# Routing instructions of a mixture-of-experts layer moved between the gates of the first three shared batches

## The edit

The first choice's four instructions come after the gates of the first half instead of before them. The rest of the routing is cut into pieces of two to four instructions, which now reach into batch 2, with the steps of the shared batches between the pieces. On TensorE the down projection of batch 0 and the first half of batch 2 come before the three counting matmuls, instead of after them. Batches 2 and 3 are written out, and the loops begin one pair later. No instruction is added or left out.

```diff
--- before.py
+++ after.py
@@ -1428,13 +1428,17 @@
             shared.gate_up(pe, 0, 0, h, True)
         for h in range(2):
             shared.gate_up(pe, 1, 1, h, False)
+        shared.down(pe, 0, 0, True)
+        shared.gate_up(pe, 2, 0, 0, False)
         pe.wait_ge(masks_ready, 1)
         pe.wait_ge(step, COUNTS_READY)
         for m, rows in enumerate((total_bf, upto, picked)):
             last = nc.tensor.matmul(bank[0][:, 0:NT * NEXP], masks[:, m, :], rows[:, :], start=(m == 0), stop=(m == 2))
         last.then_inc(counted, 1)
-        shared.down(pe, 0, 0, True)
-        with pe.Fori(1, B // 2) as pair:
+        shared.gate_up(pe, 2, 0, 1, False)
+        shared.down(pe, 1, 1, False)
+        shared.pe_turn(pe, 3, 1)
+        with pe.Fori(2, B // 2) as pair:
             for q in range(2):
                 shared.pe_turn(pe, pair * 2 + q, q)
 
@@ -1487,39 +1491,46 @@
         shared.x_low(dve, 1, 1)
         dve.wait_ge(loaded, 48)
         chain(v.tensor_reduce(best[0][:, :], prob[:, :, :], AX.X, ALU.max))
+        shared.gated(dve, 0, 0)
         first_of_best(0, prob)
-        shared.gated(dve, 0, 0)
+        shared.hidden_low(dve, 0, 0, 0)
+        shared.gated(dve, 0, 1)
         chain(v.scalar_tensor_tensor(place[:, :, :], onehot[0][:, :, :], -2.0, prob[:, :, :], ALU.mult, ALU.add))
         chain(v.tensor_reduce(best[1][:, :], place[:, :, :], AX.X, ALU.max))
-        shared.hidden_low(dve, 0, 0, 0)
+        shared.hidden_low(dve, 0, 0, 1)
+        shared.x_low(dve, 2, 0)
         first_of_best(1, place)
-        shared.gated(dve, 0, 1)
+        shared.gated(dve, 1, 0)
         dve.wait_ge(fixed, 2)
         chain(v.tensor_tensor(by_tile(picked[:, :]), onehot[0][:, :, :], onehot[1][:, :, :], ALU.add))
         chain(v.tensor_tensor_scan(cum[:, :], restart[:, :], picked[:, :], 0.0, ALU.mult, ALU.add))
+        shared.hidden_low(dve, 1, 1, 0)
         chain(v.tensor_tensor(upto[:, :], cum[:, :], picked[:, :], ALU.subtract))
         chain(v.tensor_copy(by_expert(total_bf[:, :]), by_expert(cum[:, :])[:, :, NT - 1:NT].broadcast_to([P, NEXP, NT])))
         assert done == COUNTS_READY
-        shared.hidden_low(dve, 0, 0, 1)
-        shared.x_low(dve, 2, 0)
-        shared.gated(dve, 1, 0)
+        shared.gated(dve, 1, 1)
         chain(v.tensor_copy(row_dest, over_experts(dest0[:, :])))
         chain(v.tensor_tensor(total[:, :], best[0][:, :], best[1][:, :], ALU.add))
         chain(v.tensor_scalar(total[:, :], total[:, :], 1e-20, None, ALU.add))
         chain(v.reciprocal(top[:, :], total[:, :]))
+        shared.hidden_low(dve, 1, 1, 1)
+        shared.add(dve, 0)
+        shared.x_low(dve, 3, 1)
         chain(v.tensor_tensor(weight[:, :, :], prob[:, :, :], over_experts(top[:, :]), ALU.mult))
-        shared.hidden_low(dve, 1, 1, 0)
+        shared.gated(dve, 2, 0)
         dve.wait_ge(counted, 1)
         chain(v.tensor_scalar(keep[:, :, :], by_tile(bank[0][:, 0:NT * NEXP]), float(CAP), None, ALU.is_lt))
         chain(v.tensor_tensor(place[:, :, :], by_tile(bank[0][:, 0:NT * NEXP]), over_tiles(per_expert[:, 0, :]), ALU.add))
+        shared.hidden_low(dve, 2, 0, 0)
         chain(v.tensor_tensor(place[:, :, :], place[:, :, :], keep[:, :, :], ALU.mult))
         chain(v.tensor_tensor(row_weight, weight[:, :, :], keep[:, :, :], ALU.mult))
+        shared.gated(dve, 2, 1)
         slots_of(0)
-        shared.gated(dve, 1, 1)
+        shared.hidden_low(dve, 2, 0, 1)
+        shared.add(dve, 1)
         slots_of(1)
-        shared.hidden_low(dve, 1, 1, 1)
-        shared.add(dve, 0)
-        with dve.Fori(1, B // 2 - 1) as pair:
+        shared.dve_turn(dve, 3, 1)
+        with dve.Fori(2, B // 2 - 1) as pair:
             for q in range(2):
                 shared.dve_turn(dve, pair * 2 + q, q)
         shared.dve_turn(dve, B - 2, 0)
```

## The program it belongs to

```python
x = hidden_states.reshape(-1, H)                      # 4096 tokens of 256
logits = x @ gate_w.T
scores = softmax(logits, axis=-1)
topk_w, topk_idx = top_k(scores, 2)
topk_w = topk_w / (topk_w.sum(-1, keepdims=True) + 1e-20)
capacity = ceil(1.25 * N * 2 / 8)                     # 1280
one_hot = one_hot(topk_idx.reshape(-1), 8)
pos = cumsum(one_hot, axis=0) - 1
keep = pos_of_the_token_in_its_expert < capacity
...
y = sum over the two kept experts of weight * down(silu(gate(x)) * up(x))
sh = silu(x @ ws_gate.T) * (x @ ws_up.T) @ ws_down.T
return y + sh
```

## The kernel as it stood

| | before |
|---|---|
| time, median of 3 runs (lowest to highest) | 949.62 us (945.22 to 949.7) |
| the profiled execution's own time, and its span | 949.92 us, 948.0 us |
| TensorE busy over the span | 885.1 us (93%) |
| VectorE busy over the span | 632.0 us (67%) |
| ScalarE, GpSimd busy | 424.2 us, 337.9 us |
| 597 to 612 us: TensorE, VectorE busy | 13.87 us, 13.45 us of 15 |
| 612 to 620 us: TensorE, VectorE busy | 5.74 us, 7.52 us of 8 |
| 640 to 660 us: TensorE, VectorE busy | 20.00 us, 12.49 us of 20 |
| first slots known, first send starts | 618.65 us, 619.66 us |
| first gate and up matmuls of the routed experts | 744.40 us |

### Profiler output for the unedited kernel

How to read it: one execution, slowest core, us unless ns; L and a number is a source line. 1 busy time by engine, 2 the same in 40 slices (tenths; PEclk the granted TensorE clock), 3 DMA queues, 4 the chain that set the end, 5 groups by cost and what they waited for, 6 DMA issues and landing times. The chain is left out here.

```text
span 948.0 us, 25350 instructions
## 1 busy us (share of the span) xinstructions
PE 885.1 (93%) x9203; PEld 788.2 (83%) x9203; DVE 632.0 (67%) x1886; ACT 424.2 (45%) x1011; POOL 337.9 (36%) x352
## 2 busy tenths in 40 slices
PE   1678999999989999999999999989999999999994
PEld 1556777777778888888888887889999999999994
DVE  5537878788744777777777665876666566666662
ACT  2354665666433334444443432333333355555552
POOL 4104344433430001000100100067783156666675
PEclk8898999999999999999999999999999999999997
DMA  5389300000120000100010000233432567777654
GB/s 153 89 263 415 160 22 22 22 22 11 34 78 2 25 25 25 37 32 22 22 44 12 14 25 13 89 105 128 144 110 52 121 126 138 130 139 140 98 82 49
DMA packets 77967, 76.87 MB, mean 81 GB/s; under 512 B 20539, under 2 KB 74063, under 8 KB 76623
## 3 DMA queue, kind: packets, MB, share of 16 engines
q1 hardware_dynamic: 62692, 58.14, 20.9%
q0 software_dynamic: 14592, 17.33, 10.1%
q10 hardware_dynamic: 618, 0.54, 0.4%
HBM read 34.94 MB, written 38.93 MB: 78 GB/s over the span
## 5 line engine op out<-in xcount | busy, mean ns | idle before, releaser
L1601 POOL DMA_INDIRECT out<-tok,slot_beside x80 | 125.7, 1571 | 97.3 <-ACT tok L1702 52.8
L1090 PEld LDWEIGHTS bank<-blend_hi,a_part 128*128 128x128 f16 x3072 | 102.2, 96 | 36.9 <-DVE blend_hi L879 28.7
L981 ACT ACTIVATE state<-bank 128x32 f32<-128x32 f32 x256 | 50.5, 197 | 166.4 <-PE bank L1090 164.1
L1090 PE MATMUL bank<-blend_hi,a_part 128*128 128x16 f16 x3072 | 116.3, 170 | 0.5 <-DVE blend_hi L879 0.4
L879 DVE TENSOR_TENSOR blend_hi<-gate,state 128x32 f16<-128x32 f32 x256 | 49.2, 192 | 73.2 <-ACT state L981 71.5
L796 POOL TENSOR_SCALAR ve_in<-mv_in 128x2 f32<-128x2 f32 x16 | 3.5, 217 | 223.3 <-DVE mv_in L838 223.3
L1448 POOL DMA_INDIRECT dispatched<-tok,slot_rank x64 | 66.4, 1038 | 43.1 <-DVE slot_rank L1477 23.9
L1090 PE MATMUL bank<-blend_lo,a_part 128*128 128x16 f16 x1024 | 63.9, 171 | 0.0
L882 DVE TENSOR_TENSOR blend_lo<-blend,blend_hi 128x32 f16<-128x32 f32 x256 | 49.1, 192 | 8.9
L338 POOL TENSOR_TENSOR ctx_sq<-tok 128x512 f32 (+1 forms) x16 | 16.6, 1039 | 104.2 <-DVE sums_all L527 78.9
L603 PE MATMUL bank<-fwd,xn 128*128 128x256 f32 x128 | 33.5, 409 | 21.5 <-DVE xn L456 21.5
(11 more groups left out here) (295 smaller groups left out, 2815.0 us busy)
## 6 DMA issues: line engine op xcount, KB each, us to landing
dispatched<-zeros SPq DMA_DIRECT2D x10, 1088.0 KB, 16.8
tok<-dispatched SPq DMA_DIRECT2D x40, 256.0 KB
resid<-in_x SPq DMA_DIRECT2D x16, 256.0 KB, 2.8
tok<-in_ctx_t SPq DMA_DIRECT2D x2, 2048.0 KB, 11.6
x_after_attention<-resid SPq DMA_DIRECT2D x16, 256.0 KB, 2.1
resid<-x_after_attention SPq DMA_DIRECT2D x16, 256.0 KB, 2.8
tok<-xf SPq DMA_DIRECT2D x16, 256.0 KB, 2.5
out<-resid SPq DMA_DIRECT2D x64, 64.0 KB
```

What stands on the lines that cost most here:

```text
L981: nc.scalar.activation(state[q][:, :, t, :], acc[q][:, :, t, :], ACT.Tanh, scale=1.0 / (A_UP * UP)).then_inc(tanh_done, 1)
L1090: last = nc.tensor.matmul(acc[q][:, m, t, :], a_part[i][:, k, m * P:(m + 1) * P], operand[:, k, :], start=False, stop=False, skip_group_ch ...
L1601: nc.gpsimd.indirect_dma_start(out=rows_out, out_offset=bass.IndirectOffsetOnAxis(beside[:, j, k, 1:2].bitcast(U32), 0), in_=yo[j % ECH][: ...
```

## Timing with the edit

Run time stayed within half a per cent, down by 0.33%.

The changed kernel took 943.99 us (median of 20 runs, 942.78 to 947.46), the kernel before 947.11 us (20 runs on the same chip, 945.22 to 949.7). The ratio is 0.9967 (95% interval 0.9958 to 0.9977): 3.1 us less, with 2.2 to 4.0 as interval. The profiled execution took 944.87 us, with a span of 943.1 us.

The account below looks back on a forecast made before the run. VectorE was taken to bound the kernel until about 620 us of the shared experts, TensorE from there on. Gains of 2.7 and 1.7 less 0.5, about 3.9 us, led to 946 us, range 943 to 949.5.

Parts of the forecast that it names:

- step of 2.7 us for the earlier start: Gates of batch 1's second half: 4.5 us of routing leaves, 1.8 us enters, so TensorE resumes 2.7 us earlier.
- TensorE's remaining waits: TensorE's waits for VectorE's gates after the change, claimed to be pieces of about 0.5, 0.3 and 1 us.
- step of 1.7 us for the clock: Second half of batch 2, slow after the 2.40 us wait: most of about 1.7 us lost to the clock returns.
- allowance of 0.5 us for waits in batches 2 and 3: Batches 2 and 3: the postponed 4.5 us of routing must fit there and may cost waits of 0.5 us.
- The first choice, counted as 1.8 us given away: Four instructions, run while VectorE had nothing else, now come after the first gates: 4 x 0.45 = 1.8 us.
- The step that the late slots do no harm: Slots and dispatch come some 9 us later, which fits: expert weights split by 718.9 us, routed matmuls from 744.4 us.

## Afterwards

### Why the prediction was right in its time, and where a step failed

It said 946.0 us, in 943 to 949.5, 3.6 us below the 949.62 us then known; the changed kernel took 943.99 us, and the kernel before over 20 runs 947.11 us, so the gain is 3.1 us (2.2 to 4.0). That the forecast gain comes so close is in part luck: of its three terms (2.7 for the earlier start, 1.7 for the clock, 0.5 off for later waits) only the first held, and the time itself came out 2.0 us lower because the median of 3 runs it started from was 2.5 us above that of 20. The main cause is the one it named: on VectorE, twelve routing instructions no longer run ahead of the gates of batch 1's second half, and TensorE, which waits for those gates, starts batch 2's second half 2.40 us earlier (16.34 us after ScalarE's first tanh, 18.74 and 18.76 us in two traces of the kernel before). Nothing of that is lost later: from batch 4 to the end all traces show 311.7 to 311.8 us.

The step of 2.7 us for the earlier start held, 0.3 us too large. VectorE's stretch from the first gates to the end of batch 1's second gates went from 17.99 us (602.10 to 620.09) to 15.58 us (601.04 to 616.62). The 4.55 us of routing left it, the 1.83 us of the first choice entered it, and VectorE stood idle for 0.34 us ahead of a low part, for which the profile names no other engine and which the sum had left out. TensorE's remaining waits, forecast as about 0.5, 0.3 and 1 us, were 0.20, 0.17 and 0.86 us.

The step of 1.7 us for the clock failed. The prediction took the slow half after the 2.40 us wait (4.62 us for what takes 2.88) for the fixed answer to that wait, to be had back with it. Its size was off too: behind a wait and at the full clock that half takes 3.13 or 3.14 us and not 2.88, so the fallen clock cost 1.49 us. In a second trace of the same kernel TensorE waited 2.42 us and the half took 3.14 us, at a granted clock of 1.00 (2.4 GHz) instead of 0.51 (its lower level, 1.2 GHz). With the wait filled by ten added matmuls the kernel took 0.9996 of the time of before (0.9981 to 1.0012), and its trace was as long as that second one from ScalarE's first tanh to the start of batch 4's matmuls, 33.41 against 33.40 us. So the 1.49 us are not a cost of every execution, and the gain without it is 2.4 us. TensorE's clock gate is described by the Trainium skill's page "TensorE: Matmul & The Clock Gate", in the section "What's actually happening": the activity window runs free of the kernel, so that the point at which the clock changes differs between executions. The two traces agree with it: the same instructions, the same wait to 0.02 us, and 4.62 against 3.14 us behind it.

The allowance of 0.5 us for waits in batches 2 and 3 was not needed. The postponed 4.5 us of routing fit in without a wait of TensorE behind the second half of batch 2, because they are spread: with batch 1's gates moved ahead but the whole rest of the routing left in front of batch 2's, the 2.40 us wait vanished, 1.72 us of it came back one batch later, and the kernel took 0.9993 of the time of before (0.9979 to 1.0007). The new place of the counting matmuls is the other condition: with VectorE's new order and the counting matmuls where they were, TensorE waited 5.84 us for them, and the kernel was slower than before (1.0024, 1.0009 to 1.0039).

The first choice, counted as 1.8 us given away, cost less than that. Put back ahead of the first gates in the changed kernel, it shortened VectorE's stretch by 1.06 us and TensorE's way from the tanh to batch 4 by 0.75 us; 0.70 us turned into a wait of VectorE for ScalarE. The whole time, at 0.9957 of the kernel before (0.9942 to 0.9972) beside 0.9967 (0.9958 to 0.9977), does not settle whether that is a gain.

The step that the late slots do no harm held: the rows were sent 7.5 us later (9 expected), and the expert weights were ready 15.6 us before their use, instead of 25.5 us.

What stays open: the measured 3.1 us are more than the 2.4 us of the earlier start, though the interval holds both. If the clock falls after the long wait in a part of the executions of the kernel before, the average gains something there; two traces, one with it and one without, do not give the share. The mean granted clock of each whole execution hints at it. It lies in two series, since in the traces the first 40 us run at 0.79 or at 1.00, and in each series some executions lie lower, at 0.973 to 0.976 and at 0.984 to 0.985, and take longer: in the kernel before 27 of 52, with medians of 948.9 us against 946.8 and 946.3 us for the others on two chips; in the changed kernel 4 of 20. The first trace of the kernel before is one of the lower ones (0.975) and the second is not (0.977). But a mean does not say where the clock fell: the changed kernel's own traced execution is one of its four (0.984), and it has no fall behind its waits in this stage. So the share stays open.

### What to carry to other kernels

Count what the slower engine does before each result that the faster one waits for, not its total: moving work behind such a result pays only if it is then cut small enough for the next results not to wait, and if the other engine asks for the moved work's results later too. Take a slow stretch seen in one trace for a cost of every execution only when more traces of the same kernel show it. Measure inside a stage, between two landmarks, when the differences are less than the scatter of what runs ahead of it.

### What the runs showed of the hardware

The granted clock fell or stayed with the same work ahead of it. After the 0.73 or 0.74 us of idle time at the start of this stage, the way to ScalarE's first tanh took 6.02 to 6.11 us in five of the eight traces and 4.97 or 4.98 us in three, and the granted clock from 593.1 to 600.9 us was 0.78 in the five and 1.00 in the three. In the changed kernel and with the first choice back the clock is seen in the first matmuls, 2.03 us for twelve against 1.58. After a 2.4 us wait it fell in one trace and not in another of the same kernel; after 1.72 us it held in the one trace that has such a wait (1.00 over the 48 matmuls behind it), and after 5.84 us it fell (24 down matmuls in 5.06 us instead of 2.88, a granted clock of 0.52 from 616.0 to 621.6 us). The stage's own start lay between 593.10 and 595.89 us, although the kernels do not differ ahead of it.
